# Four-layer transformer-like chain on one core: scales of layer 1 spread by TensorE, and a reordered start of layer 2

## What was changed

The transposed and spread channel scales are made by four TensorE transposes of a broadcast column (`scales_t`) in step 2, and one ScalarE copy brings them to `swb`; the first `linear1` waits for that copy, since it writes the same bank. The transfers are gone. ScalarE makes the high part of the first diagonal ahead of `t0_hi(2)`. In step 14, GpSimd subtracts the low parts of group 0's first two tiles only after `hm` of that step is made and after its weight load is issued. The mixing of the first group's tiles 2 and 3 goes block by block (blocks 0 and 1 ahead of the integers' transposes, 2 and 3 behind), each block releasing its own feature row; three of the four low parts are VectorE's, one is GpSimd's, where it was two and two. VectorE splits the quantisation of tile 14 around tile 2's and tile 3's low parts, and ScalarE and GpSimd take some tasks in another order. The table transfers of layers 2 and 3 wait for both stores.

```diff
             def tables(l):
-                sp.wait_ge(d_agg, 16 * (l + 1))
+                sp.wait_ge(d_agg, 16 * COND_LAYERS if l else 16)
                 mixed = aggd[l * BATCH:(l + 1) * BATCH, :].rearrange("(t b) n -> b t n", b=BPT)
...
             load_tap(4)
             load_xin(2)
-            sp.wait_ge(s_sw, 1)
-            sp.dma_start(swd.rearrange("k p -> p k"), wsc[:, 1, :], allow_slow_non_contiguous=True).then_inc(d_sw, 16)
...
                 if n >= 2 and n + 1 < TILES:
                     load_xin(n + 1)
-                if n == 2:
-                    sp.wait_ge(d_sw, 16)
-                    sp.dma_start(swb[:], swd.rearrange("k p -> (k p)").partition_broadcast(P)).then_inc(d_swb, 16)
                 if n >= 3:
...
             def t_lo():
-                for kt in (0, 2):
-                    pool.wait_ge(s_th, kt + 1)
-                    nc.gpsimd.tensor_tensor(tl[:, kt], tf[:, kt], th[:, kt].bitcast(F32), ALU.subtract).then_inc(s_tlp, 1)
+                pool.wait_ge(s_th, 2)
+                nc.gpsimd.tensor_tensor(tl[:, 1], tf[:, 1], th[:, 1].bitcast(F32), ALU.subtract).then_inc(s_tlp, 1)
...
                 if t == 10:
                     diag_rest(0)
-                if t == TILES - 2:
-                    x_lo(0, 0)
-                    x_lo(0, 1)
                 if t == 2:
...
                     pool.wait_ge(s_atc, 1)
                 load_w2((t - 2) // 2, ((wgr, wg), (wur, wu)) if t % 2 else ((wda, wd),))
+                if t == TILES - 2:
+                    pool.wait_ge(s_hm, t + 1)
+                    x_lo(0, 0)
+                    x_lo(0, 1)
                 x_after_1(t - 2)
...
             diag_lo(TILES - 1)
             x1_lo(TILES - 1)
+            t_lo()
             x1_bias(TILES - 1)
-            t_lo()
             x_after_1(TILES - 2)
...
             def t_hi_p(c):
                 for kt in range(KT):
-                    act.wait_ge(s_tr2, (c - 1) * KT + kt + 1)
+                    act.wait_ge(s_tr2, KT - 1 + (c - 1) * KT + kt + 1)
                     nc.scalar.activation(th[:, kt], p_pre[kt][:], ACT.Copy).then_inc(s_th, 1)
             def rows2_out(c, j):
                 act.wait_ge(s_cond, c * GT + j + 1)
                 if j == 0 and c == 1:
-                    act.wait_ge(s_tlp, 2)
-                    act.wait_ge(s_tld, 2)
+                    act.wait_ge(s_tlp, 1)
+                    act.wait_ge(s_tld, 3)
                     act.wait_ge(d_tab, 16 * 5 * BPT)
...
                     x_hi(0, 0, 16, False)
                     x_hi(0, 1, 16, False)
+                if t == 2:
+                    act.wait_ge(s_swt, 1)
+                    nc.scalar.activation(swb[:], bank[6][:], ACT.Copy).then_inc(s_swb, 1)
                 integers_t(t - 2)
...
             mixed(2)
             tap_hi(3)
+            diag_hi1(0)
             t0_hi(2)
-            diag_hi1(0)
             hidden_hi(1)
             mixed1(0)
             for t in range(2, TILES):
                 step(t)
             x_hi(0, 2, 32)
             x_hi(0, 3, 32)
-            integers_t(TILES - 2)
             x1_hi(TILES - 1)
             diag_hi1(TILES - 1)
+            integers_t(TILES - 2)
             t_hi()
...
                 dve.wait_ge(s_y1, t + 1)
-                dve.wait_ge(d_swb, 16)
+                dve.wait_ge(s_swb, 1)
                 if t >= 1:
...
             def t_rows():
-                dve.wait_ge(s_cond, GT)
                 dve.wait_ge(d_bias, 16)
...
                 for kt in range(KT):
+                    if kt < KT - 1:
+                        dve.wait_ge(s_tr2, kt + 1)
+                    else:
+                        dve.wait_ge(s_cond, GT)
                     v.tensor_tensor(tf[:, kt], p_pre[kt][:], bias23[:], ALU.add).then_inc(s_tf, 1)
                     if kt == 2:
-                        lo(1)
+                        lo(0)
+                lo(2)
                 lo(3)
...
-            quantised(TILES - 2)
+            absmax(TILES - 2)
+            scale(TILES - 2)
+            inverse(TILES - 2)
             x_lo(0, (2,))
+            rounded(TILES - 2)
+            x_lo(0, (3,))
             row_sum_0(TILES - 1)
-            x_lo(0, (3,))
+            integers(TILES - 2)
             t_rows()
...
                 if t >= 1:
                     pe.wait_ge(s_yt, t)
+                else:
+                    pe.wait_ge(s_swb, 1)
                 for k in range(KT):
...
                     last.then_inc(s_wqt, 1)
+            def scales_t():
+
+                pe.wait_ge(s_sw, 1)
+                pe.wait_ge(s_wqc, KT)
+                for k in range(KT):
+                    last = nc.tensor.transpose(bank[6][:, k * P:(k + 1) * P], wsc[:, 1, k:k + 1].to_broadcast([P, P]), ident[:])
+                last.then_inc(s_swt, 1)
+
             def step(t):
...
                 if t == 1:
                     mixed(2)
+                if t == 2:
+                    scales_t()
                 base(t)
...
                 pe.wait_ge(s_gl, 1)
                 for j in tiles:
-                    if j < 2:
-                        pe.wait_ge(s_xclp, j + 1)
-                    else:
-                        pe.wait_ge(s_xcld, j - 1)
+                    pe.wait_ge(s_xclp, j + 1)
                     for kt in (0, 1, 3, 2):
...
                             last = mm(p_pre[kt][:, j * P:(j + 1) * P], x, w, start=(n == 0), stop=(n == 2))
                     last.then_inc(s_cond, 1)
+
+            def cond_late(blocks):
+
+                pe.wait_ge(s_xcld, 2)
+                for kt in blocks:
+                    cols = slice(kt * P, (kt + 1) * P)
+                    for j in (2, 3):
+                        xp = (xch[:, j % 2, cols], xcl[:, j % 2, cols])
+                        for n, (x, w) in enumerate(parts(xp, (bdh[:, j], bdl[:, j]))):
+                            last = mm(p_pre[kt][:, j * P:(j + 1) * P], x, w, start=(n == 0), stop=(n == 2))
+                    if kt < KT - 1:
+                        last.then_inc(s_tr2, 1)
+                    else:
+                        last.then_inc(s_cond, 2)
...
                 if c:
-                    pe.wait_ge(s_tld, 2 + (c - 1) * KT + kt + 1)
+                    pe.wait_ge(s_tld, 3 + (c - 1) * KT + kt + 1)
+                elif kt == 1:
+                    pe.wait_ge(s_tlp, 1)
                 else:
-                    pe.wait_ge(s_tld if kt % 2 else s_tlp, kt // 2 + 1)
+                    pe.wait_ge(s_tld, kt if kt else 1)
...
             cond((0, 1), True)
             lora(n)
+            cond_late((0, 1))
             integers_t(n - 1)
-            cond((2, 3))
+            cond_late((2, 3))
             linear1(n - 1)
```

More of the change, by code:

```diff
@@ L109, in build @@
         aggd = nc.dram_tensor("aggd", [COND_LAYERS * BATCH, AGB], F32, kind="Internal").ap()
-        swd = nc.dram_tensor("swd", [KT, P], F32, kind="Internal").ap()
         xc = sb("xc", [P, 2, D], F32)
@@ L288, in build @@
         s_mix, s_w0p = sem("s_mix"), sem("s_w0p")
-        d_sw, d_swb, d_agg, d_tab, d_b1b = (sem(f"d_{n}") for n in "sw swb agg tab b1b".split())
+        d_agg, d_tab, d_b1b = (sem(f"d_{n}") for n in "agg tab b1b".split())
+        s_swt, s_swb = sem("s_swt"), sem("s_swb")
         s_const, s_junk = sem("s_const"), sem("s_junk")
@@ L1070, in rows_out @@
                 if c < LAST:
-                    act.wait_ge(s_tr2, (c + 1) * KT)
+                    act.wait_ge(s_tr2, KT - 1 + (c + 1) * KT)
                 elif k == 0:
@@ L2050, in cond3 @@
                 if c < LAST:
-                    pe.wait_ge(s_tld, 2 + (c + 1) * KT)
+                    pe.wait_ge(s_tld, 3 + (c + 1) * KT)
                 elif n == c * GT:
```

## The computation

```python
x = x + lora_ffn(grouped_conv(x, cond))     # layer 0: 9 taps, base product, router, top 2 of 28 LoRA experts
x = x + quant_linear(cond_mix1(x))          # layer 1
x = x + swiglu_ffn(cond_mix2(x))            # layer 2: 512 -> 1792 -> 512
x = x + top2_of_3_experts(cond_mix3(x))     # layer 3
# x is 64 x 32 x 512, FP32; cond_128 is 64 x 128
def cond_mix(x):     # per batch row b, att from a small MLP on cond_128
    agg_w = einsum("bk,koi->boi", att, weight)
    return einsum("boi,bih->boh", agg_w, x) + (att @ bias_k)[:, :, None]
def quant_linear(x): # fake_quant: clip(round(x / s), -128, 127) * s, s = max|.| / 127
    return einsum("bsi,oi->bso", per_token_fake_quant(x), per_channel_fake_quant(w)) + b
```

## Baseline

| | value |
|---|---|
| time, median of 3 (range) | 754.24 us (753.8 to 756.57) |
| profiled execution, its own time | 755.97 us |
| its span | 754.2 us |
| granted TensorE clock, mean | 0.995 |
| TensorE matmul busy | 733.4 us (97%) |
| VectorE busy | 461.3 us (61%) |
| GpSimd busy | 344.5 us (46%) |
| ScalarE busy | 299.2 us (40%) |
| store of the scales, issue to landing | 10.51 us |
| load of the spread scales | 5.10 us |

### Its profile

One profiled execution on the slowest core, in us unless ns is written; L12 is line 12 of the kernel. 1 busy time (PEld: TensorE's weight loads), 2 busy tenths in 40 slices (PEclk: granted clock), 3 DMA queues, 4 the chain that ended last, 5 costly groups with the idle time before them and its releaser, 6 DMA issues.

```text
span 754.2 us, 11081 instructions
## 1 busy us (share of the span) xinstructions
PE 733.4 (97%) x3575; PEld 595.4 (79%) x3591; DVE 461.3 (61%) x1059; ACT 299.2 (40%) x576; POOL 344.5 (46%) x383
## 2 busy tenths in 40 slices
PE   9898999999899999999999999998899999999997
PEld 5676778786688888888888888887788887888886
DVE  4966676778522245672567345886678788555443
ACT  5543454443432334243434334232454453434331
POOL 3546667775334613121221015868454634564640
PEclk9999999999999999999999999999999999999999
DMA  8666447544043002200221102423413212121200
GB/s 288 124 109 174 159 146 198 167 140 141 15 141 109 30 25 76 96 29 1 84 74 39 30 26 71 169 57 126 169 43 112 71 43 72 57 85 43 71 28 29
DMA packets 45448, 69.17 MB, mean 92 GB/s; under 512 B 21793, under 2 KB 22145, under 8 KB 45137
## 3 DMA queue, kind: packets, MB, share of 16 engines
q1 hardware_dynamic: 35488, 38.03, 16.9%
q0 software_dynamic: 9152, 29.69, 12.9%
q10 hardware_dynamic: 752, 0.74, 0.3%
HBM read 45.29 MB, written 17.66 MB: 83 GB/s over the span
## 4 chain that ended last, share of the span: by engine, by line
PE 80%; DVE 12%; issue 3%; DMA 2%; ACT 1%; POOL 1%; SPq 0%; DVEq 0%; ACTq 0%; POOLq 0%
PE bank L2182 24%; PE bank L2038 11%; PE bank L2165 11%; PE bank L2133 11%; PE bank L1849 6%; PE bank L1780 3%; PE bank L1885 2%; PE bank L2144 2%; PE bank L1917 1%; DMA swd<-wsc 1%; DVE junk L1485 1%; PE bank L2058 1%; PE bank L1897 1%; PE bank L1998 1%; PE bank L1797 1%
## 5 line engine op out<-in xcount | busy, mean ns | idle before, releaser
L1637 DVE TENSOR_TENSOR sil<-bank,sil 128x512 f32<-128x512 f32 x56 | 38.6, 689 | 97.6 <-PE bank L2182 97.6
L2182 PE MATMUL bank<-th,wgr 128*128 128x512 f32 x224 | 89.0, 397 | 1.8 <-POOL tl L585 1.8
L2182 PE MATMUL bank<-th,wur 128*128 128x512 f32 x224 | 88.0, 393 | 0.0
L2182 PE MATMUL bank<-tl,wgr 128*128 128x512 f32 x224 | 87.9, 392 | 0.0
L2182 PE MATMUL bank<-tl,wur 128*128 128x512 f32 x224 | 87.7, 391 | 0.0
L2038 PE MATMUL bank<-wda,hh 128*128 128x512 f32 x224 | 87.6, 391 | 0.0
L2038 PE MATMUL bank<-wda,hl 128*128 128x512 f32 x224 | 87.3, 390 | 0.0
L2133 PE MATMUL bank<-wda,xch 128*128 (+1 forms) x272 | 84.6, 392 | 1.3 <-DVE xcl L1663 1.3
L1104 ACT ACTIVATE hh<-sil 128x512 fp32r<-128x512 f32 x56 | 35.4, 632 | 115.6 <-DVE sil L1637 115.6
L1096 ACT ACTIVATE sil<-bank 128x512 f32<-128x512 f32 x56 | 33.4, 597 | 96.6 <-PE bank L2182 96.5
L1639 DVE TENSOR_TENSOR hl<-sil,hh 128x512 fp32r<-128x512 f32 x56 | 45.3, 809 | 39.1 <-ACT hh L1104 39.1
(11 more groups left out here) (352 smaller groups left out, 1792.9 us busy)
## 6 DMA issues: line engine op xcount, KB each, us to landing
tap<-in_x_taps_dram SPq DMA_DIRECT2D x16, 260.0 KB, 3.5
xin<-in_x_rows_dram SPq DMA_DIRECT2D x16, 256.0 KB, 3.0
xd<-xo SPq DMA_DIRECT2D x16, 256.0 KB, 3.1
xc<-xd SPq DMA_DIRECT2D x16, 256.0 KB, 4.2
xres<-xd SPq DMA_DIRECT2D x4, 1024.0 KB, 5.4
xd<-xres SPq DMA_DIRECT2D x4, 1024.0 KB, 5.0
tsd<-tf SPq DMA_DIRECT2D x4, 1024.0 KB, 4.2
raw<-in_w_dram POOLq DMA_DIRECT2D x16, 256.0 KB, 3.0
```

Of the source, the lines that this page charges most:

```text
L1637: v.tensor_tensor(hf[:, m % 2], p_pre[(2 * m + 1) % 3][:], sil[:, m % 2], ALU.mult).then_inc(s_hf, 1)
L2182: last = mm(p_pre[(2 * m + b) % 3][:], w[:, (m * KT + kt) * P:(m * KT + kt + 1) * P], x[:, kt], start=(kt == 0 and n == 0), stop=(kt == KT ...
```

## Expected

TensorE was taken to bound the kernel (733 of 754 us busy). Gains of 4.0 (scales), 1.0 (first diagonal), 1.3 (tile 14) and 2.8 us (layer 2) summed to 9.1 us, giving 745.1 us, between 742.2 and 748.8.

## On the chip

Run time went down by 0.59%.

The kernel after takes 749.61 us (median of 6, 748.01 to 751.47) against 754.02 us for the kernel before (6 runs, 751.96 to 756.57): a ratio of 0.9941 with a 95% interval of 0.9918 to 0.9964, so 4.4 us less, between 2.7 and 6.2. The two profiled executions are 6.46 us apart (755.97 and 749.51 us); that of before lies 1.95 us above its kernel's median, that of after at its median.

The account below looks back on a forecast made before the run.

Parts of the forecast that it names:

- the first diagonal: Layer 1's first mixing: ScalarE's high part moves ahead of a 0.6 us copy, cutting TensorE's 1.27 us wait; gain 1.0 us.
- tile 14: At tile 14: holding back two GpSimd subtractions ends TensorE's 1.36 us idle time for the gating chain; gain 1.3 us.
- the start of layer 2: Into layer 2: mixing by block, one low part on GpSimd, brings first gate matmul and units sooner; net gain 2.8 us.
- way to a slower kernel: TensorE's stream: new waits cut several gaps, each bringing half clock, losing more than the gain; about 757 us, slower chance 0.02.
- the scales' term: Step 3 of layer 1: without VectorE's wait for scales, 4.5 us go, less 0.44 for transposes; net 4.0 us.
- the four transposes: Layer 1, TensorE: spreading the scales by four more transposes costs about 0.44 us.
- nothing is taken back later: Behind the changed places: steady units are bound by TensorE, so the whole 9.1 us gain reaches the end.

## Review

### Why the prediction was right in its direction and too large in its size

**The outcome and its cause.** The forecast was 745.1 us, 9.1 us less, with a chance of 0.93 for more than 0.5% faster; the kernel takes 749.61 us against 754.02, 4.4 us less, and 749.61 lies above the range that ended at 748.8. The gain is waits of TensorE that went away. Without the slow clock behind them, by the traces, they are: about 2.2 us in step 3 (VectorE no longer stands for the transfer of the scales), 1.5 us at tile 14 (GpSimd no longer subtracts beside VectorE's gating chain) and 1.0 us at the start of layer 2, less 0.4 for four more transposes and 0.4 for a new collision. That sums to 3.9 us. The tile 14 and layer 2 part alone took 0.9958 of the time before, 3.2 us less, and is the larger timed part; the scales alone took 0.9993 (0.997 to 1.0016), so their gain is seen in the trace and not certain in the time.

Fewer falls of the clock are not what was gained. On one chip the executions whose mean granted clock was 1.000 took 752.3 us on the mean for the kernel before (9 of 19), 751.6 with the scales alone (4 of 10), 750.0 with the tile 14 and layer 2 part alone (3 of 4) and 748.6 for the kernel after with only the first diagonal as before (3 of 10). The kernel after had a mean clock under 1.000 in 3 of its 6 executions, the kernel before in 16 of 32. The forecast's way to a slower kernel, new gaps with the half clock behind them and about 757 us, did not come: in the trace of the kernel after the clock stayed at 1.00 behind the two new waits of 1.28 and 0.95 us.

**Wrong: the scales' term, 4.0 us.** It took the whole excess of step 3 over step 4, 14.66 less 10.16 us, from one profiled execution, and called it the price of VectorE's wait for the scales. Part of that was TensorE at a granted clock of 0.88 on the mean, that is, some microseconds at 1.2 in place of 2.4 GHz behind a wait of 1.99 us for `hm`, the gating chain's result. When the same kernel was traced again, TensorE waited the same 1.99 us, and the clock stayed at 1.00 behind it: the distance from the `hm` transposes of tile 2 to those of tile 4 was 22.55 us in place of 24.82. A steady pair of steps takes 20.30. Of the 2.27 us between the two traces 1.62 are the slow clock, and 0.65 come from the transfer of the scales, for which VectorE stood 3.55 us in the first trace and 2.91 in the second. A kernel with the same transfers and a new start of layer 2 stood 3.44 us for it and took 23.10 us at full clock. So the wait was worth 2.2 to 2.8 us, less 0.4 for the transposes, where the forecast had 4.0. The slow clock behind it is not paid every time: in 32 later executions of the kernel before, the mean clock was 1.000 in 16. The page of the profile could have warned me: its execution took 755.97 us where the median was 754.24, and its mean clock was 0.995. Among 19 executions taken on one chip, the nine with a mean clock of 1.000 took 751.7 to 752.91 us, and the other ten 753.01 to 758.26.

The Trainium skill ("TensorE: Matmul & The Clock Gate", section "What's actually happening") says of a kernel's start that the same kernel shows different numbers of slow matmuls from run to run. The two traces of one kernel agree with it in kind, and show it in the middle of the kernel too: step 3 at a clock of 0.88 in one, at 1.00 in the other.

**Wrong: the first diagonal, 1.0 us.** The step said that the low part of the first block-diagonal matrix, ready sooner, ends TensorE's 1.27 us wait for it. It did (0.26 us stayed), but GpSimd was then free sooner as well and took its next subtraction at 34.01 us, in the middle of VectorE's four conversions of layer 1's weights (33.32 to 36.31 us). These rose from 1.42 to 2.99 us, and TensorE waited 1.28 us for them instead. With that subtraction held until the conversions were over, they took 1.68 us and the stretch was 1.30 us shorter; with the diagonal back where it was, 0.40 us shorter. So the step is worth -0.4 us as made, and 0.9 us with the subtraction held. These are differences of single traces; the times (748.41 us held, 749.25 us with the diagonal back) have overlapping intervals. The Trainium skill, in "SBUF — State Buffer", section "Who interferes with whom", says that VectorE's two-port operations, which `tensor_scalar` can be, and GpSimd share one pair of ports, which whoever comes first keeps for its whole instruction. The trace agrees: the conversion that began 0.24 us after the 1.48 us subtraction took 1.51 us, where one takes 0.42 us alone, and ended just behind it.

**Right: the four transposes and tile 14.** The four transposes that spread the scales were put at 0.44 us; with them and without the early diagonal, the distance from the `hm` transposes of tile 1 to those of tile 2 is 12.25 us against 11.80. Holding GpSimd's two subtractions at tile 14 until the gating chain is done was put at 1.3 us; the distance from tile 13 to 14 fell by 1.53 us, and by as much in the kernel without the scales' part. Two operations of the chain took 2.44 us beside the subtractions and 0.57 us ahead of them.

**Too large: the start of layer 2, 2.8 us.** The step said that mixing the first group block by block, with one low part on GpSimd in place of two, lets the first gate product begin 1.2 us sooner and ends the first units 3.5 us sooner, less something for a new wait. The first part came true: the gate product begins 9.49 us behind the `hm` transposes of tile 15, before 10.68. Up to the last integers' transposes, which stand in layer 2's first units, the gain is 2.1 to 2.2 us, against traces of before in which the clock fell there; but 1.1 us of these are the slow clock: with the gap ahead of the gate product filled by idle matmuls, which left the wait as it was, the trace had full clock there and was 1.1 us shorter. So 1.0 us belongs to the new order as such; its parts were not tested one by one. Of the new order's waits, the one that the step named, about 0.5 us for the low part of tile 3, was 0.22 us. The larger one had no figure in the step, which said only that GpSimd would stretch VectorE: the last two low parts of `tl` took 2.87 us on VectorE, beside GpSimd's 1.41 and 1.73 us operations, where one takes 0.68 us alone, and TensorE waited 0.95 us for them.

**Not shown: "nothing is taken back later".** In the first traces of before and after, the last integers' transposes are 7.4 us apart and the last matmuls 6.5 us. But the later stages differ more between two traces of one kernel: from the last integers' transposes to layer 3's first token transposes 324.71 and 327.25 us before, 325.21 after. The clock had fallen at about 517 and 541 us in one of the two and at neither place in the other, so this scatter belongs to the executions and not to the change. The four traces with no fall behind the last integers' transposes take, from there to the last matmul, 546.90 us before, 546.93 with the scales alone, 547.82 after and 547.69 with the tile 14 and layer 2 part alone. Whether the 0.8 to 0.9 us are a loss by the new start or scatter stays open. One thing did change: ahead of layer 3 TensorE waited 1.91 to 1.94 us for VectorE's `hot` in the four traces with the transfers of the scales, and in the four without them it waited 0.90 to 1.31 us for the transfer of layer 3's first tokens instead. Why is not tested.

**What the traces and the times say together.** I set the start of the last integers' transposes against 200.0 us, which is that of the second trace of before (201.09) less the 1.1 us of slow clock at the start of layer 2. The kernel after is then 4.0 us ahead, and the time 4.4 us lower by its ratio. With the first diagonal as before it is 4.3 us ahead and 3.8 lower, with GpSimd's subtraction held 5.0 and 5.0, and with the tile 14 and layer 2 part alone 2.5 and 3.2. With the scales alone it is 1.8 us ahead (the same 1.1 us taken off) and the time 0.5 us lower, which the interval allows (up to 2.3). With the gaps filled it is level, and the time is 2 us higher by its ratio; that isn't explained.

### What to carry to other kernels

A term read from one profiled execution holds only if the execution is typical: compare its own time and its mean granted clock with the median and with a second trace, price a wait by its idle time, and count the slow clock behind it by its chance. A wait for a transfer has a spread of its own: here VectorE stood 2.42 to 3.55 us for the same one. When an operation is made ready sooner, ask what the engine that made it starts next, and beside whom: here GpSimd's next subtraction doubled four conversions of VectorE and took the whole gain. Holding GpSimd, which was off the path, until the conversions were done gave 1.30 us back in the trace.

### What was not expected of the hardware

The same wait of 1.99 us had a slow clock behind it in one trace and full clock in the next. So had two waits of TensorE at the passage into layer 3: those of 1.91 us (ahead of 515 us) and 1.30 us (ahead of 541 us) had the half clock behind them in the second trace of the unchanged kernel (means of 0.91 and 0.86 over the stretches), and the same waits, 1.94 and 1.30 us, had full clock behind them in the first. With three earlier gaps filled by idle matmuls, the trace had full clock behind the filled ones and half clock behind the wait of 1.91 us that was left, and the kernel was 0.26% slower; its clock fell in 7 of 10 executions. The other 3 were slower too, 752.29 to 753.16 us against 750.07 to 752.12, so the clock is not all of that loss.
